# A twelve-stage transformer kernel: first cross attention overlapped, quantising and convolutions placed anew, and 32-column tiles for weighing

## The chip, the cores and the metric

One Trainium2 chip; the same program runs on its 8 cores, one item of the batch on each, with nothing exchanged. The metric is the device time in microseconds of the slowest core.

## The reference, cut to what matters

Each core has x of 128 tokens by 256 features and a context of the same shape, and passes x through four layers of self attention, cross attention and feed-forward, each on a layernorm of x and added to x. 16 heads everywhere.

```python
x = x + L0_attn(ln(x))           # elu+1 features, cumsum of phi(k)*v, times phi(q)/4, @Wo
x = x + L0_xattn(ln(x), ctx)     # 128 channels x 256 positions, head width 8: softmax over 256, masked
x = x + L0_ffn(ln(x))            # silu gate, hidden 1024
x = x + L1_attn(ln(x))           # causal softmax attention, head width 16, @Wo + bo
x = x + L1_xattn(ln(x), ctx)     # as above with int8-rounded x, wq, output and wp
x = x + L1_ffn(ln(x))            # block-of-32 rounding (MX) of x, of the inner values and of 3 weights 1024x256
x = x + L2_attn(ln(x))           # rotary softmax attention
x = x + L2_xattn(ln(x), ctx)     # one head, masked memory readout
x = x + L2_ffn(ln(x))            # top-2 of 8 experts as low-rank additions to a shared gated FFN
x = x + L3_attn(ln(x))           # grouped keys, alibi, window mask
x = x + L3_xattn(ctx, ctx, ln(x))# long convolution of k_i*v_j (16 heads, kernel 256 long) plus D*k*v, times q
x = x + L3_ffn(ln(x))            # ternary weights
```

The softmax of the large attentions is written as exp(scores - max), weighed values and a sum of the same exponentials, then a division. The convolutions of L3_xattn need only the context, and the rounding of the weights of L1_ffn needs only the weights, so either can run anywhere before its use.

## The kernel before, in words

All five engines run hand-written programs: `tensor_program`, `scalar_program`, `vector_program`, `gpsimd_program`, `sync_program`. Each is strictly in order; the order of the calls at the end of each function is the schedule. Waits are on counters that `inc` and `at` name. There is no planner.

**Stages.** The twelve stages follow one another. The end of a stage is `down` (matmuls into bank 3, which hold the residual), then `norm` on VectorE (L1109 to L1118, with the power -0.5 done by `rstd_of` on GpSimd, L1578), then `features` on TensorE (two transposes, L314), copies by ScalarE (L894), and the projections of the next stage.

**Matmuls.** All go through `mm` (L293), so rows carry the tile names. A matmul in f32 is two instructions in the trace. `warm(bank, n)` issues n matmuls of identb with 512 columns whose result nobody reads; FILL sets how many there are ahead of each stage.

**First cross attention (L0x).** `l0x_rows` puts biases and the mask into banks with matmuls of two partitions and 256 columns. q and k are split into a high and a low part (`split_k`, `split_q`, ScalarE copies `high_k`, `high_q`). The rows of scores are computed in four groups of four banks, VectorE takes their maxima (16 reductions, L1175), and only behind the last of them TensorE transposes all maxima (L462); ScalarE and VectorE split the result into `nm` (`max_hi`, `max_lo`, L1149). After that come eight groups g: `scores` (transposed scores, 25 partitions in four strips), `less_max` (matmuls of nm and pick), exponentials on ScalarE (L951), `weigh`, four matmuls over 256 columns with 64 columns of `v64` that hold the values of one head and a 1 for the sum. Between them four `mx_weight` turns. Then `l0x_sums` copies the sums to other partitions (L933), and `l0x_out` divides (L1183, L1185, four L1188, L1191).

**Quantising (MX).** 12 pieces i of the weights of L1F, three matrices of four. VectorE makes the block maxima (`mx_blocks`, L1298, ahead of the first piece of a matrix) and four operations (`mx_weight`, L1319 to L1326); GpSimd adds and subtracts (L1583, L1585) into one of two buffers `mxq`, which it may write only when TensorE has transposed piece i-2; TensorE transposes (L678), ScalarE copies out. Pieces 0 to 4 are in L0x, 5 and 6 in L0F, 7 to 9 in L1, 10 and 11 in L1x. `q8_weight` rounds the two weights of L1x (in L1, one ahead of `max_lo`).

**Large attentions (L1, L2, L3, and L1x with other tiles).** `seed`, `scores` (f32, 16 to 32 partitions, four strips side by side, 64 instructions), `maxima` (L1200), transposing of the maxima (L508), `max_hi`/`max_lo`, 16 matmuls nm,pick, exponentials (L962), then for L1, L2 and L3 16 matmuls of 128 columns of `v128` by 128 columns of E. v128 holds zeros, ones and the values; GpSimd clears it in `values_frame` (L1594, L1597) ahead of each of them, ScalarE fills it in four copies. `normalise` divides halves of 64 partitions, two reciprocals and two products for each half (L1210, L1213).

**Convolutions.** `conv_diagonal` adds D to the Toeplitz tiles on VectorE (16 operations, L1447, in L1), GpSimd makes `kv` (L1632, in L1x), `conv(g)` is 24 matmul instructions over 64 columns, with a copy of ScalarE (L991): conv(0) to conv(2) in L1F, conv(3) in L2x.

## Time and profile before

| | |
|---|---|
| time, median of 3 runs | 298.02 us (297.92 to 298.77) |
| time of the profiled execution | 298.08 us |
| span of its slowest core (core 1) | 296.2 us |
| spans of the 8 cores | 290.0 to 296.2 us |
| share of the full TensorE clock granted to core 1 | 0.885 |
| busy: PE / DVE / ACT / POOL | 259.9 / 175.6 / 69.3 / 68.0 us |
| instructions: PE / DVE / ACT / POOL | 1738 / 344 / 154 / 80 |

All times of the trace are us from the start of the span of core 1. PE is TensorE, PEld its weight loads, DVE VectorE, ACT ScalarE, POOL GpSimd. A busy PE includes the warm matmuls, so its 88% of the span is no measure of useful work. In a timeline row stand the start, the length from the first start to the last end, engine, line and operation, output and inputs with their sizes, the count, and in brackets the idle time of the engine ahead of it with its releaser.

### The profile page before, as it was taken

Reading aid. Unit: us, or ns where it says so; the run is one execution under the profiler, and the core shown is the slowest. Engines: PE = TensorE matmul, PEld = TensorE weight load, DVE = VectorE, ACT = ScalarE, POOL = GpSimd, SP = SyncE. Lnnn points to the kernel's source line nnn. Section 1 sums busy time; section 2 is a strip of 40 time slices with the busy share of each in tenths; the row PEclk is TensorE's granted clock in tenths of the full one; section 3 lists DMA queues with packets and bytes.
Section 4 is the critical chain, followed back from the end, with each engine's and each line's share of the span. In section 5 each row is a group of like instructions: output and inputs, shape, how many; then the busy total and the mean of one; then the engine's idle time right before and its main releaser. Section 6 shows DMA issues by size and latency. Waiting matters only on the chain.

```text
span 296.2 us, 4214 instructions; the slowest of 8 cores (290.0 to 296.2 us)
## 1 busy us (share of the span) xinstructions
PE 259.9 (88%) x1738; PEld 194.6 (66%) x1738; DVE 175.6 (59%) x344; ACT 69.3 (23%) x154; POOL 68.0 (23%) x80
## 2 busy tenths in 40 slices
PE   6996799998987679879889988987999999699686
PEld 4873365665956377658458566855899986386265
DVE  1548899928549997358358926163254642647812
ACT  2125043433212140312132200402131202130021
POOL 5010036530944600006602300000004403000600
PEclk9968557999999959997598799798999999959999
DMA  6999994009946600400000000023000000000000
GB/s 130 271 213 336 337 341 155 2 0 315 385 155 219 199 0 3 124 2 1 0 0 2 0 0 2 0 53 162 0 2 2 1 0 2 0 2 0 0 0 18
DMA packets 7674, 25.44 MB, mean 86 GB/s; under 512 B 1748, under 2 KB 5076, under 8 KB 6246
## 3 DMA queue, kind: packets, MB, share of 16 engines
q1 hardware_dynamic: 7656, 25.18, 26.5%
q8 instruction: 13, 0.21, 0.3%
q14 instruction: 5, 0.04, 0.0%
HBM read 25.05 MB, written 0.13 MB: 85 GB/s over the span
## 4 chain that ended last, share of the span: by engine, by line
PE 53%; DVE 24%; issue 12%; POOL 4%; ACT 3%; DMA 2%; SPq 0%; POOLq 0%; DVEq 0%; ACTq 0%
PE bank L293 51%; DVE ng L1200 2%; DVE ng L1175 2%; DVE mxw L1321 2%; DMA w<-in_w 2%; POOL E L1570 2%; DVE mxw L1323 1%; DVE mxw L1319 1%; DVE o L1210 1%; POOL rstd L1578 1%; DVE mxl L1268 1%; DVE h L1118 1%; DVE mxw L1326 1%; PE bank L678 1%; DVE mxb L1298 1%
## 5 line engine op out<-in xcount | busy, mean ns | idle before, releaser
L293 PE MATMUL bank<-identb 128*128 128x512 bf16 x189 | 54.5, 428 | 1.8 <-DVE ng L1200 1.7
L1578 POOL TENSOR_TENSOR rstd<-ve,mhalf 128x1 f32<-128x1 f32 x12 | 6.6, 550 | 125.4 <-DVE ve L1114 125.3
L293 PEld LDWEIGHTS bank<-identb 128*128 128x128 bf16 x189 | 18.8, 107 | 22.6 <-issue 6.2
L1583 POOL TENSOR_TENSOR mxw<-mxw 128x512 f32<-128x512 f32 x13 | 18.6, 1434 | 63.8 <-DVE mxw L1326 52.9
L293 PE MATMUL bank<-hT,w 128*128 128x128 f32 x172 | 22.2, 290 | 3.2 <-ACT hT L894 1.8
L293 PEld LDWEIGHTS bank<-hT,w 128*128 128x128 f32 x172 | 21.1, 203 | 4.6 <-issue 2.4
L293 PE MATMUL bank<-nm,pick 64*128 64x128 f32 (+1 forms) x96 | 18.5, 353 | 4.7 <-DVE nm L1149 4.7
L293 PEld LDWEIGHTS bank<-nm,pick 64*128 64x128 f32 x96 | 16.4, 256 | 8.1 <-DVE nm L1149 7.4
L894 ACT COPY hT<-bank 128x128 f32<-128x128 f32 x22 | 4.8, 269 | 61.1 <-PE bank L314 61.1
L1200 DVE TENSOR_REDUCE ng<-bank 128x4 f32<-128x512 f32 x16 | 9.9, 682 | 14.6 <-PE bank L293 14.6
L293 PE MATMUL bank<-w2f,mxT 128*64 128x256 f32 x64 | 18.4, 441 | 0.0
L1210 DVE RECIPROCAL o<-bank 64x128 f32<-64x128 f32 x12 | 10.6, 922 | 11.5 <-PE bank L293 11.4
L1585 POOL TENSOR_TENSOR mxq<-mxw 128x512 bf16<-128x512 f32 x12 | 16.6, 1383 | 0.9
L293 PEld LDWEIGHTS bank<-mxraw 128*128 128x128 f32 x96 | 13.7, 223 | 1.1 <-ACT w0f L991 0.8
L293 PE MATMUL bank<-mxraw 128*128 128x64 f32 x96 | 13.8, 306 | 0.7 <-ACT w0f L991 0.7
L293 PEld LDWEIGHTS bank<-w2f,mxT 128*64 128x64 f32 x64 | 9.4, 157 | 6.3 <-issue 2.8
L1321 DVE TENSOR_TENSOR mxw<-mxraw,mxb 128x512 f32<-128x512 f32 x12 | 13.6, 1130 | 0.0
L1110 DVE BATCH_NORM_STATS2 stats<-bank 128x6 f32<-128x256 f32 x8 | 3.5, 432 | 16.2 <-PE bank L293 16.2
L293 PE MATMUL bank<-w1x,w2f 128*128 128x128 f32 x112 | 12.7, 275 | 0.0
L293 PEld LDWEIGHTS bank<-w1x,w2f 128*128 128x128 f32 x112 | 12.6, 192 | 0.0
L1323 DVE SCALAR_TENSOR_TENSOR mxw<-mxw,mxb 128x512 f32<-128x512 f32 x12 | 12.5, 1040 | 0.0
L962 ACT ACTIVATE E<-bank 128x512 f32<-128x512 f32 x16 | 8.9, 600 | 8.3 <-PE bank L293 8.3
(255 smaller groups left out, 461.8 us busy)
## 6 DMA issues: line engine op xcount, KB each, us to landing
w2f<-in_w2f SPq DMA_DIRECT2D x1, 4104.0 KB, 17.7
mxraw<-in_mx SPq DMA_DIRECT2D x3, 1024.0 KB, 21.0
w0f<-in_w0f SPq DMA_DIRECT2D x3, 1024.0 KB, 16.8
w<-in_t SPq DMA_DIRECT2D x3, 768.0 KB, 4.6
w<-in_w SPq DMA_DIRECT2D x1, 2048.0 KB, 27.9
w0f<-in_w2f SPq DMA_DIRECT2D x1, 2048.0 KB, 7.8
mxraw<-in_ssm SPq DMA_DIRECT2D x1, 2048.0 KB, 9.6
w<-in_w SPq DMA_DIRECT2D x4, 256.0 KB, 5.4
```

The lines of the kernel that those rows point to most:

```text
L293: return e.matmul(out, lhsT, rhs, start=start, stop=stop, skip_group_check=True)
L894: e.copy(hT[:, c, :], psum[4 * c][:, 0:128]).then_inc(*inc("hT", L, c))
L962: e.activation(head_view(E[:, :], L, r), psum[4 + r][:, :].rearrange("p (a b w) -> p a b w", a=2, b=2), ACT.Exp, scale=0.25).then_inc(*inc ...
L1175: e.tensor_reduce(ng[:, o_:o_ + 5:4], psum[4 * (g % 2) + r][:, :].rearrange("p (c s) -> p c s", c=2), AX, ALU.max, negate=True).then_inc(* ...
L1200: e.tensor_reduce(head_view(ng[:, 0:16], L, r)[:, :, :, 0], psum[r][:, :].rearrange("p (a b w) -> p a b w", a=2, b=2), AX, ALU.max, negate ...
L1210: e.reciprocal(o[mine, c * 128:c * 128 + 128], u[other, c, :]).then_inc(*inc("rec", L, a, c))
L1321: e.tensor_tensor(u3, s3, hi, ALU.min).then_inc(*inc("mxu", *key, 1))
L1323: e.scalar_tensor_tensor(out=c3, in0=c3, scalar=kc, in1=a, op0=ALU.mult, op1=ALU.max).then_inc(*inc("mxu", *key, 2))
L1570: e.tensor_tensor(pd[:, s, :, :], y5[:, c, s, :, :], qv[:, s, :].unsqueeze(2).broadcast_to([128, 8, 8, 8]), ALU.mult).then_inc(*inc("pq", ...
L1578: e.tensor_tensor(rstd[:, :], ve[:, :], mhalf[:, :], ALU.pow).then_inc(*inc("rstd", L))
L1583: e.tensor_tensor(u, u, c, ALU.add).then_inc(*inc("mxp", *key))
L1585: e.tensor_tensor(dst, u, c, ALU.subtract).then_inc(*inc("mxo", *key))
```

## The change: what it does, and the diff

**L0x.** The heads are placed in the q/k tiles in another order (`_thrice`). The key bias no longer comes by matmul: `split_k` adds it in two operations of 256 columns in place of one of 512, and ScalarE makes high_k in two. Only the mask is seeded, by bf16 matmuls of one partition. `most(g)` (the row scores) goes first through one half cp of the heads and both token halves, then through the other; the maxima are transposed in two turns (`turn_max(0)`, `turn_max(1)`) into two tiles nm0x. The transposed scores, subtraction and exponentials of half 0 stand between the row scores of half 1. There are four units u with four banks each. `weigh(u)` is 32 instructions for 16 matmuls over 256 columns, each with 32 weight columns and with the output in one of four strips of 32 partitions: eight with values (v32), eight with ones (ones32), whose sums lie on the partitions of their values. The sum copies go; the output is one product of 128 partitions.

**L1, L2, L3.** Weighing uses 32-column tiles of `vslot` and `ones16`: 32 matmuls (64 instructions) for 16, the four heads of a group in four strips. `normalise` is one reciprocal and one product of 128x128 for each half. values_frame goes; vslot is cleared once at the start; v_copy is one ScalarE operation. Wv's and Wo's heads are permuted on the host, as is the order of pick.

**Order.** MX pieces 0, 1 now in L0x, 2, 3 in L0F, 4 to 7 in L1, 8 to 10 in L1x, 11 in L1F; q8_weight(0) behind max_lo of L1, q8_weight(1) in L1x. conv_diagonal in L2 behind max_lo, kv on GpSimd behind rstd of L2, all four conv in L2x and around it. FILL of L2x and L2F from 7 to 1.

On TensorE the transposes of pieces 2 and 3 stand ahead of the residual of L0F, that of piece 4 in L1 where 7 was, those of 5, 6, 7 and q8_weight(0) behind the down of L1, those of 8, 9, 10 and q8_weight(1) behind the weighing of L1x, that of 11 behind the gate and up matmuls of L1F. In L2x conv(0) comes first, conv(1) ahead of the transposing of the exponentials, conv(2) and conv(3) last. GpSimd's order is: pieces 0, 1, rstd of L0F, pieces 2, 3, rstd of L1, pieces 4 to 7, rstd of L1x, pieces 8 to 10, rstd of L1F, piece 11, the first inner half of L1F, rstd of L2, kv, rstd of L2x. On SyncE the loads of w3 and w2f wait for weigh(3) in place of weigh(7); the convolution table is still loaded once piece 7 is out.

```diff
-        FILL = {..., "L2x": 7, "L2F": 7, ...}
+        FILL = {..., "L2x": 1, "L2F": 1, ...}
+        MAXB = [(0, 1, 2, 3), (4, 5, 6, 7), (0, 1, 2, 3), (0, 1, 2, 0)]
+        EXPB = [(5, 6, 7, 4), (5, 6, 7, 4), (1, 2, 5, 6), (7, 4, 0, 1)]
+        MXBANK = {1: 1, 2: 1, 3: 2, 4: 0}
@@ tensor_program, l0x_rows @@
-                    mm(..., two("l0xk", c * 128, 128), two("sm"), start=c % 2 == 0)
+                    mm(..., at24, masked, start=c % 2 == 0)
@@ tensor_program, l0x @@
+                def turn_max(cp):
+                    bk = take(4 - 4 * cp, "maxlo0", cp)
+                    warm(bk, FILL_MAXIMA["L0x"])
+                    for r in range(4):
+                        w.wait_ge(*at("negmax0", 2 * cp + 1, r))
+                    for tc in range(2):
+                        o_ = tc * 16 + 8 * cp
+                        i = e.transpose(bk[0:8, tc * 128:tc * 128 + 128], ng[:, o_:o_ + 8], ident[:, :])
+                def weigh(u):
+                    cp, s = u // 2, u % 2
+                    for k in range(2):
+                        for c in range(2):
+                            for r in range(4):
+                                hd, cc = 4 * r + 2 * cp + c, 2 * cp + c
+                                w.wait_ge(*at("exp0", u, r))
+                                lhsT = ones32[:, cc * 32:cc * 32 + 32] if k else v32[:, (s * H + hd) * 32:(s * H + hd) * 32 + 32]
+                                i = mm(psum[3][SLOT * r:SLOT * r + 32, k * 256:k * 256 + 256], lhsT, E0[:, s, hd, :],
+                                       start=u + k + c == 0, stop=u == 3 and c == 1)
+                for g in range(3):
+                    most(g, range(4))
+                turn_max(0)
+                scores(0, range(3))
+                less_max(0, range(3))
+                scores(0, (3,))
+                less_max(0, (3,))
+                most(3, (0, 1))
+                scores(1, (0,))
+                less_max(1, (0,))
+                most(3, (2,))
+                scores(1, (1, 2))
+                less_max(1, (1, 2))
+                most(3, (3,))
+                scores(1, (3,))
+                less_max(1, (3,))
+                weigh(0)
+                turn_max(1)
+                scores(2, range(4))
+                less_max(2, range(4))
+                scores(3, range(3))
+                less_max(3, range(3))
+                weigh(1)
+                scores(3, (3,))
+                less_max(3, (3,))
+                weigh(2)
+                weigh(3)
@@ tensor_program, softmax_values @@
-                            i = mm(bk[:, a // 2 * 128:...], v128[L][:, hd * 128:hd * 128 + 128],
-                                   E[:, hd * 128:hd * 128 + 128], start=n % 2 + k == 0, stop=True)
+                        for k in range(2):
+                            for c in range(4):
+                                n_ = 4 * r + c
+                                lhsT = ones16[:, 32 * b:32 * b + 32] if k else vslot[:, 32 * n_:32 * n_ + 32]
+                                i = mm(bk[32 * c:32 * c + 32, k * 128:k * 128 + 128], lhsT, E[:, n_ * 128:n_ * 128 + 128],
+                                       start=b + k == 0, stop=b == 1)
@@ tensor_program, calls @@
             l1x_kv()
-            mx_weight(4)
+            for i in range(2):
+                mx_weight(i)
             l0f()
-            for i in range(5, 7):
-                mx_weight(i)
             l1()
-            for i in range(8, 10):
-                mx_weight(i)
-            for n in range(2):
-                q8_weight(n)
+            for i in range(5, 8):
+                mx_weight(i)
+            q8_weight(0)
             l1x()
             l1f()
@@ vector_program @@
             def l0x():
+                split_k(1)
+                for c in range(2):
+                    split_q(c)
+                most(0, range(2))
+                for c in range(2, 4):
+                    split_q(c)
+                most(0, range(2, 4))
+                most(1, range(4))
+                most(2, (0,))
+                max_lo0(0)
+                most(2, range(1, 4))
+                most(3, range(4))
+                max_lo0(1)
             def l0x_out():
-                for a in range(4):
-                    e.tensor_tensor(o[place(a), :], psum[1][place(a), ...], q8t[place(a), :], ALU.mult)
+                e.tensor_tensor(o[:, :], psum[3][:, 0:256], q8t[:, :], ALU.mult)
             def normalise(L):
                 for a in range(2):
                     w.wait_ge(*at("pv", L, a))
-                    for c in range(2):
-                        e.reciprocal(o[mine, c * 128:c * 128 + 128], u[other, c, :])
-                    for c in range(2):
-                        e.tensor_tensor(oT[mine, c, :], u[mine, c, :], o[mine, c * 128:c * 128 + 128], ALU.mult)
+                    e.reciprocal(o[:, a * 128:a * 128 + 128], psum[1 + a][:, 128:256])
+                    e.tensor_tensor(oT[:, a, :], psum[1 + a][:, 0:128], o[:, a * 128:a * 128 + 128], ALU.mult)
@@ vector_program, calls @@
             l0x()
+            mx_blocks(0)
-            for i in range(5):
+            for i in range(2):
                 mx_weight(i)
             l0x_out()
             norm("L0F", x[:, :], "x", "L0x")
-            mx_weight(5)
-            mx_weight(6)
+            for i in range(2, 4):
+                mx_weight(i)
             ...
+            mx_blocks(1)
             norm_sum("L1")
-            for i in range(7, 9):
+            for i in range(4, 6):
                 mx_weight(i)
             k_copy("L1", 2)
-            mx_weight(9)
+            mx_weight(6)
             maxima("L1")
-            q8_weight(0)
             max_lo("L1")
-            q8_weight(1)
-            conv_diagonal()
+            q8_weight(0)
+            mx_weight(7)
             normalise("L1")
             norm_sum("L1x")
             q8(h[:, :], "q")
+            mx_blocks(2)
+            mx_weight(8)
             maxima("L1x")
             max_lo("L1x")
-            for i in range(10, 12):
+            q8_weight(1)
+            for i in range(9, 11):
                 mx_weight(i)
             normalise_l1x()
             ...
             mx_out(gq[:, 0:256], 0, 8, ("h",))
+            mx_weight(11)
             ...
             max_lo("L2")
+            conv_diagonal()
             normalise("L2")
```

## Rows read from the trace of the kernel before

**Rows 1.** The page, part 4: shares of the chain that ended last.

```profile
PE 53%; DVE 24%; issue 12%; POOL 4%; ACT 3%; DMA 2%; SPq 0%; POOLq 0%; DVEq 0%; ACTq 0%
```

**Rows 2.** Timeline, L0x up to the split of the maxima.

```profile
12.36 2.43 PE L293 MATMUL bank<-tables 2*128 2x256 f32 x8
...
25.28 9.65 DVE L1175 TENSOR_REDUCE ng<-bank 128x2 f32<-128x512 f32 x16
...
36.20 0.41 DVE L1149 TENSOR_TENSOR nm<-bank,nm 16x256 fp32r<-16x256 f32 x1 [1.28 <-ACT nm L916]
```

**Rows 3.** Timeline, L0x, subtraction to the features of L0F.

```profile
43.85 1.22 PE L293 MATMUL bank<-nm,pick 64*128 64x256 f32 x4
...
51.92 0.73 PE L293 MATMUL bank<-nm,pick 64*128 64x256 f32 x4
...
52.91 1.94 PE L293 MATMUL bank<-w2f,mxT 128*64 128x256 f32 x8
...
61.37 3.67 PE L293 MATMUL bank<-w2f,mxT 128*64 128x256 f32 x16
...
72.41 0.44 PE L314 MATMUL bank<-ident,h 128*128 128x128 f32 x2 [0.67 <-DVE h L1118]
```

**Rows 4.** Stretches: us; busy of PE, PEld, DVE, ACT, POOL; PEclk, DMA, GB/s.

```profile
43.10:48.20 5.10, 5.10 (x19) 3.06 (x18) 5.10 (x5) 1.09 (x2) 3.71 (x4) 0.55 0.83 301
...
53.00:61.00 8.00, 8.00 (x44) 4.82 (x44) 7.22 (x14) 4.24 (x8) 3.73 (x4) 1.00 0.00 0
...
188.30:193.60 5.30, 5.30 (x35) 5.19 (x34) 1.77 (x2) 0.56 (x2) 0.00 (x0) 0.74 0.01 3
```

**Rows 5.** Timeline: an MX operation of VectorE alone, and beside GpSimd's.

```profile
40.15 0.69 DVE L1321 TENSOR_TENSOR mxw<-mxraw,mxb 128x512 f32<-128x512 f32 x1
...
42.12 1.38 POOL L1583 TENSOR_TENSOR mxw<-mxw 128x512 f32<-128x512 f32 x1 [21.39 <-DVE mxw L1326]
...
42.29 1.76 DVE L1321 TENSOR_TENSOR mxw<-mxraw,mxb 128x512 f32<-128x512 f32 x1
```

**Rows 6.** Timeline, L1: maxima, subtraction, conv_diagonal, down.

```profile
99.96 2.47 DVE L1200 TENSOR_REDUCE ng<-bank 128x4 f32<-128x512 f32 x4
...
105.22 3.67 PE L293 MATMUL bank<-nm,pick 64*128 64x128 f32 x16 [1.50 <-DVE nm L1149]
...
107.63 4.29 DVE L1447 SCALAR_TENSOR_TENSOR mxraw<-x,mxraw 128x128 f32<-128x128 f32 x16
...
115.77 1.69 PE L293 MATMUL bank<-identb 128*128 128x512 bf16 x7
...
117.48 1.13 PE L293 MATMUL bank<-w,oT 128*128 128x256 f32 x4
```

**Rows 7.** Timeline, L1x: transposes ahead of projections, and of the output.

```profile
123.97 0.38 PE L314 MATMUL bank<-ident,q8t 128*128 128x128 f32 x2
...
145.31 0.63 PE L544 MATMUL bank<-ident,q8t 128*128 128x128 f32 x2
```

**Rows 8.** Timeline, L1F: convolution; VectorE beside GpSimd's clearing.

```profile
156.37 2.79 PE L293 MATMUL bank<-mxraw 128*128 128x64 f32 x24
...
162.33 2.97 DVE L1268 TENSOR_SCALAR mxl<-mxs 128x16 f32<-128x16 f32 x1
```

**Rows 9.** Timeline, L2: scores, subtraction, reciprocals, down; last row L3.

```profile
181.18 1.17 PE L293 MATMUL bank<-kT,qT 32*128 32x128 f32 x32 [0.70 <-ACT w1x L977]
...
185.85 2.06 PE L293 MATMUL bank<-nm,pick 64*128 64x128 f32 x16 [0.23 <-DVE nm L1149]
...
191.80 1.77 DVE L1210 RECIPROCAL o<-bank 64x128 f32<-64x128 f32 x2 [6.00 <-PE bank L293]
...
196.26 1.13 PE L293 MATMUL bank<-w,oT 128*128 128x256 f32 x4 [0.76 <-DVE oT L1213]
...
271.63 1.13 PE L293 MATMUL bank<-w,oT 128*128 128x256 f32 x4
```

**Rows 10.** Timeline: the transposes ahead of L2F.

```profile
208.07 0.41 PE L314 MATMUL bank<-ident,h 128*128 128x128 f32 x2
```

More of the change, by code:

```diff
@@ L146, in bias @@
             return row[:, at0 + o:at0 + (size if n is None else o + n)]
-        def two(name, o=0, n=None):
-            at0, size = ROW[name]
-            return rows2[:, at0 + o:at0 + (size if n is None else o + n)]
-        srow, one, one128 = bias("sm"), ones[64:65, :], ones[64:65, 0:128]
+        one, one128 = ones[64:65, :], ones[64:65, 0:128]
+        at24, masked = bias("at24").bitcast(BF), bias("masked").bitcast(BF)
         w0 = sb("w0", 2048 + 1152)
@@ L281, in build @@
         AFTER = {p: L for p, L in zip(STAGES, STAGES[1:])}
-        FILL = {"L0x": 4, "L0F": 8, "L1": 7, "L1x": 10, "L2": 7, "L2x": 7, "L2F": 7, "L3": 7, "L3q": 4, "L3x": 7, "L3F": 8}
+        FILL = {"L0x": 4, "L0F": 8, "L1": 7, "L1x": 10, "L2": 7, "L2x": 1, "L2F": 1, "L3": 7, "L3q": 4, "L3x": 7, "L3F": 8}
         FILL_MAXIMA = {"L0x": 4, "L1": 5, "L1x": 4, "L2": 4, "L3": 5}
@@ L416, in l0x, with scores @@
                                 i.then_inc(*inc("rows0", g, r))
-                def group(g):
-                    return g // 4, g // 2 % 2, g % 2, 2 + 2 * (g % 3)
-                def scores(g):
-                    s, cp, rp, b = group(g)
-                    for k in range(2):
-                        take(b + k, "exp0", g, k)
+                def scores(u, rs):
+                    cp, s = u // 2, u % 2
+                    for r in rs:
+                        take(EXPB[u][r], "exp0", u, r)
@@ L457, in l0x @@
-                scores(0)
-                bk = take(0, "maxlo", "L0x")
-                warm(bk, FILL_MAXIMA["L0x"])
-                w.wait_ge(*at("negmax0", 3, 3))
-                for tc in range(2):
-                    i = e.transpose(bk[0:16, tc * 128:tc * 128 + 128], ng[:, tc * 16:tc * 16 + 16], ident[:, :])
-                i.then_inc(*inc("maxT", "L0x"))
-                scores(1)
-                scores(2)
-                for g in range(3):
-                    less_max(g)
-                take(1, "o", "L0x")
@@ L574, in l1 @@
                 softmax_values("L1")
-                down("L1", "l1o", [("oT", "L1", 1, c) for c in range(2)], oT, l1o)
+                down("L1", "l1o", [("oT", "L1", c) for c in range(2)], oT, l1o)
             def l1x_kv():
@@ L629, in l2 @@
                 softmax_values("L2")
-                down("L2", None, [("oT", "L2", 1, c) for c in range(2)], oT, l2o)
+                down("L2", None, [("oT", "L2", c) for c in range(2)], oT, l2o)
             def l3():
@@ L647, in l3 @@
                 softmax_values("L3")
-                down("L3", "l3o", [("oT", "L3", 1, c) for c in range(2)], oT, l3o)
+                down("L3", "l3o", [("oT", "L3", c) for c in range(2)], oT, l3o)
             def l0f():
@@ L697, in l1f @@
                         i.then_inc(*inc("mxg", half, n))
-                for g in range(1, 3):
-                    conv(g)
+                mx_weight(11)
                 for half in range(2):
@@ L1590, in mx_weight @@
                 mx_out(mxq[i % 2][:, :], i, 16, ("w", *MXW[i]))
-            def values_frame(L):
-                e.memset(v128[L], 0.0).then_inc(*inc("zeros", L))
-                w.wait_ge(*at("zeros", L))
-                for a in range(4):
-                    e.memset(four(v128[L], a, 1), 1.0).then_inc(*inc("ones", L))
             e.memset(ones[:, :], 1.0).then_inc(*inc("ones", "all"))
```

389 lines of the change are left out of this document (185 added, 204 removed).

## The prediction

> **What bounds the kernel now.** I read the page's chain first: 53% of the span lies on TensorE, 24% on VectorE [rows 1]. The spans of the cores differ little, so no one core has a trouble of its own. Then I went through the timeline of core 1 stage by stage, since the kernel is a chain of twelve stages and a share of the whole span says little; last, granted clocks by stretch.
>
> In L0x the reader sees three phases. VectorE takes 16 maxima without a pause, 9.65 us from 25.28 [rows 2], while TensorE waits. Only then is the split of the maxima done, at 36.61. From there to 65.04 TensorE works without a gap through eight subtractions and eight weighings [rows 3]. A weighing of four matmuls is eight instructions in 1.94 us, so 0.24 us each; ScalarE is busy 4.24 of 8 us there and no bound [rows 4]. TensorE ran at half clock for most of the time up to 48.2 and at full clock from 53 to 61 [rows 4].
>
> In L1, L2 and L3 the path from the subtraction to `down` is 12.3 us (105.22 to 117.48) and 10.4 us (185.85 to 196.26) [rows 6, 9]. It holds some 5 us of weighing [rows 4], two pairs of reciprocals at 1.77 us a pair [rows 9] and TensorE's fill.
>
> **L0x, to the features of L0F: -12.1 us.** The seeding loses 2.43 us at about half clock [rows 2] and gains some 0.85; 1.2 us of that reaches the first maximum, the rest waits for VectorE's linear attention. Two 0.45 us splits of q move behind the first two maxima. So they begin near 25.28 - 1.2 - 0.9 = 23.2. Eight of 16 maxima (4.8 us) and those splits give 28.9; from the last maximum to the split nm it was 36.61 - 34.93 = 1.7 us [rows 2], so subtraction can begin at 30.6, not 36.7.
>
> From there TensorE has four units. At full clock a unit is 1.4 us of subtraction (two rows of 0.73 [rows 3]), 0.7 of scores and a weighing; at half clock 2.45 (two of 1.22) and 0.8. The weighing in four column strips isn't in the trace. It has 32 instructions of 0.21 us of columns (the row: 0.24 with its overhead). If strips do not overlap, a unit is 6.8 us; if four run at once, 1.7. The nearest row is the scores, four strips of partitions: 32 instructions of 128 columns in 1.17 us, 37 ns each [rows 9], where one after the other they would be 107. That is a gain of almost three with the issuing in it. For twice the columns I take 60 ns, so 1.9 us, at half clock 3.4. The last row scores and second turn of the maxima add 1.5 to 2.9 us (0.8 more when cold). All of it is 18.2 us at full clock, 30.3 at half.
>
> The Trainium skill ("TensorE: Matmul & The Clock Gate", Part 3, "Measured speedup vs the span model") gives 2.38 times for three column strips. Scaled to four strips that is 3.2 times, an estimate by which a weighing is 2.1 us in place of 1.9 and the sum below comes out about 1.5 us longer. No run here shows two adjacent strips of columns.
>
> Before, the clock stayed low for some 11 us of unbroken work from 36.7 on [rows 4]. Taking the same: half clock to 41.6 does 36% of the work, the rest takes 11.6 us, so the weighing ends near 53.2 instead of 65.04: -11.9.
>
> TensorE then needed 72.41 - 65.04 - 0.67 (its wait for h) = 6.7 us for the keys of L1x, one MX transpose and the fill [rows 3]; one transpose more makes 7.2. Features of L0F: 60.3, for 72.41. VectorE is just under cover: split of the second maxima near 43.5, block maxima 3.2 (four reductions of one size with L1's, 2.47 [rows 6], and four short ones), a piece alone 2.1 (four operations, three like the 0.69 row at a 0.6 pitch), a piece beside GpSimd 4.3 (two of them 1.76 [rows 5]), output 3.1 (a reciprocal of 256 columns, by 1.77 for two of 128 [rows 9], and three of some 0.42), norm 2.0, so 58.3. If this cover goes, each us of VectorE costs one. The sum copies and three products of 32 partitions go from the output; TensorE hides that gain. All initial loads are in by 53 (DMA share 0.00 [rows 4]), and the weights of L0F and L1 are among the earlier of them.
>
> **L0F and up to L1's features: 0.** TensorE now waits for GpSimd's piece 3 ahead of the residual, about 1.4 us; the two transposes behind `down` go, and with them as much ahead of L1's fill. The third block maxima (3.2 us) fit VectorE's gap before `down`; without it they would cost 3.
>
> **L1: -6.2.** Two pieces stand ahead of k's copy as before (one beside GpSimd), so maxima begin only 0.7 us sooner (99.96 [rows 6]). q8_weight(0) leaves the way: 102.43 to 105.22 was 2.8 us, now about 1.0, so -2.5 together. With no pause the 16 subtractions should take L2's 2.06 and not 3.67 [rows 6, 9]: -1.6. Weighing: 64 instructions, 2.4 us at 37 ns; but in L2 the clock was 0.74 of full over this stretch [rows 4], so I take 3.4, with full serial work (6.8 or more) as the other bound. Behind it, one reciprocal and product a half put VectorE (2.3 us after the first half) under TensorE's residual, bias and fill (about 2.7, of which the seven warm matmuls are 1.69 [rows 6]). So from weighing to `down` it is 6.1 where it was 8.2 (L2: 188.3 to 196.26, 8.0 [rows 4, 9]): -2.1. VectorE has q8_weight(0) and piece 7 ahead of the division, 4.6 us from the split; they end about with the weighing. Conv_diagonal's 4.29 us [rows 6] go.
>
> **L1x: +5.3.** GpSimd may write piece 7 only when TensorE has transposed piece 5, which now stands behind L1's `down`; rstd of L1x and TensorE's own q8_weight(0), bias and fill queue behind it. That moves the features (123.97 [rows 7]) by +2.1. Then VectorE has q8_weight(1), piece 9 and piece 10, 2.5 + 2.1 + 4.3 us, behind the split; GpSimd ends piece 10 2.7 us later (two of 1.38 [rows 5]); TensorE transposes it and q8_weight(1) ahead of a fill at half clock, so the output's transposes (145.31 [rows 7]) move by another 3.2. Block maxima 2 and piece 8 are hidden by the scores.
>
> **L1F: 0.** The clearing of v128 held VectorE 2.97 us for a 0.17 us operation [rows 8]: about -1.7. Piece 11 on GpSimd costs +0.8. Three convolutions go that VectorE hid; TensorE is then idle between and may enter L2 at half clock: +0.9, a guess between 0 and 5.
>
> **L2: -2.6.** Weighing from 188.3 to 191.7, residual and fill 2.0, `down` at 193.7 for 196.26 [rows 9]. Conv_diagonal ends at 190.1, just as the first half is weighed. **L2x: +3.4.** Four convolutions, 24 instructions each in 2.79 us [rows 8], where there was one, and 12 warm matmuls less. conv(0) puts the features 0.7 later, conv(1) the readout 1.4 more, conv(2) and (3), 5.6 us, end at 211.3, so L2F's transposes at 211.5 for 208.07 [rows 10]. kv's two GpSimd operations are done in L2's projections, ahead of the one operation that they could hold. **L3: -1.8**, as L2 with the bias; `down` was at 271.63 [rows 9]. Clearing of v128 there was covered by projections.
>
> **Sum:** -12.1 + 0 - 6.2 + 5.3 + 0 - 2.6 + 3.4 - 1.8 = -14.0. The profiled execution took 298.08 us, span 296.2; that gives 284.1. The median is 298.02, the same.
>
> **Rivals.**
> *Early clock.* Denser work in L0x raises the clock from 30.6 on: the weighing ends at 48.8, but VectorE then ends at 54 and TensorE at 56, so -4.3; some of L1x's fill runs warm too: 278. For it: the kernel at 53 to 61 held full clock with such a mix. Against: 11 cold us before.
> *More given back by quantising.* Features of L1x at half clock (+2), L2's projections cold (+2), VectorE late in L0x (+2): 290. For it: 1.76 in place of 0.69 whenever GpSimd works [rows 5], and pieces now in L1F.
> *Two at a time.* If only two strips overlap, L0x's weighings cost +8 and the three attentions +2 each: 298, no change.
> *Serial strips: slower.* Each matmul still streams all 128 partitions of E, unlike the scores, whose strips share them out. With no overlap L0x weighs for 34 us in place of 9 (+25) and the attentions +5 each: 324. It decides in `weigh` and `softmax_values`, and turns the sign when fewer than about two strips overlap. The row for partitions speaks against it, no row excludes it.
> *The change doing less than it says:* the overlap in L0x needs ready banks. Bank 0 of `most(3)` r 3 waits for r 0 of the same group; worth about 1 us only, within the range.
>
> **How the numbers follow.** Forecast 0.50 (own range 279 to 289), early clock 0.17, more given back 0.17, two at a time 0.08, serial 0.06, another small net 0.02. The number is the likeliest case's, 284. 276 to 293 takes in the first three and leaves out some 0.18. A measurement of this kernel tells 0.3% (0.9 us) from no change: faster 0.88 (the first three and half of the fourth), same 0.03, slower 0.09.
>
> **What would show it.** Right: in L0x, ng rows in two runs of eight with exponentials between; 32 weighing instructions in 1.9 us at full clock; weighing's end at 51 to 55; L1's `down` 6 us earlier relative to its features; POOL piece 7 behind L1's `down` with rstd behind it; L2x 3 us longer. Wrong: instructions with 32 weight columns over 80 ns each in L1 to L3; clock 0.5 through all of L0x (weighing's end near 61); VectorE the releaser of L0F's features; L1x not longer.

## The result, and the profile after

The kernel after takes **282.69 us** in the median of four runs (280.11 to 285.2) where the one before, on the same chip, takes 297.97 (297.46 to 298.77): 15.3 us less; the ratio is **0.9445 (95% interval 0.940 to 0.949)**. The forecast was 284.0 with a range of 276 to 293. The profiled execution is the fastest of the four (280.11 us, span 278.3 on core 3, spans 275.4 to 278.3), so its trace shows 17.9 us less span than that of before and not 15.3. In some executions of some kernels here one die ran at a much lower clock than the other, and these are left out of the times given; ratios also leave out an execution more than 1.5% above its kernel's fastest, here the one of 285.2, so that 0.9445 is a little under the ratio of the two medians.

On the page's chain TensorE now holds 58% for 53%, VectorE 16% for 24% [rows 1].

L0x, timeline of core 3 (columns as in [rows 2]):

```profile
12.62 0.59 PE L267 MATMUL bank<-tables 1*128 1x256 bf16 x4
...
15.19 0.42 DVE L1485 TENSOR_TENSOR x<-x,bank 128x256 f32<-128x256 f32 x1 [1.28 <-PE bank L267]
...
22.56 4.26 DVE L1163 TENSOR_REDUCE ng<-bank 128x2 f32<-128x512 f32 x7
...
27.91 1.65 PE L267 MATMUL bank<-nm,pick 64*128 64x256 f32 x6 [0.23 <-DVE nm L1168]
...
36.95 1.93 PE L267 MATMUL bank<-w2f,mxT 128*32 128x256 f32 x16
...
42.97 0.41 DVE L1168 TENSOR_TENSOR nm<-bank,nm 8x256 fp32r<-8x256 f32 x1 [6.37 <-ACT nm L935]
...
50.24 1.07 PE L267 MATMUL bank<-w2f,mxT 128*32 128x256 f32 x16
...
54.04 1.76 DVE L1189 RECIPROCAL q8t<-bank 128x256 f32<-128x256 f32 x1 [0.93 <-PE bank L267]
...
60.66 0.38 PE L288 MATMUL bank<-ident,h 128*128 128x128 f32 x2
```

Stretches of the same core (columns as in [rows 4]):

```profile
27.90:40.50 12.60, 12.59 (x66) 8.41 (x66) 4.54 (x7) 4.45 (x8) 0.00 (x0) 0.50 1.00 332
43.00:49.40 6.40, 5.96 (x53) 3.66 (x53) 6.26 (x15) 3.54 (x7) 0.51 (x1) 0.73 0.62 200
50.20:54.00 3.80, 3.80 (x66) 2.15 (x66) 2.91 (x3) 0.60 (x1) 2.49 (x3) 1.00 0.00 0
```

The subtraction begins at 27.91 (36.7 before), but TensorE then runs at half clock for 14 us, to 42.0 (the first stretch shows 12.6 us of it). The last two weighings, at full clock, are 64 instructions from 50.24 to some 53.7: 54 ns each, where a strip by itself would need 213. So all four strips run at once. (`mxT` and `wpT` in these rows are the names under which the trace has the two kinds of weights, values and ones; `E,tables` is the same in L1 to L3.)

L1 (first five rows), then L1x and one row of L1F:

```profile
77.69 3.12 POOL L1588 TENSOR_TENSOR mxw<-mxw 128x512 f32<-128x512 f32 x1 [2.86 <-DVE mxw L1324]
...
82.20 0.40 PE L672 MATMUL bank<-identb,mxq 128*128 128x128 bf16 x4 [1.29 <-POOL mxq L1590]
...
89.91 2.00 PE L267 MATMUL bank<-nm,pick 64*128 64x128 f32 x16 [0.23 <-DVE nm L1139]
...
92.38 1.96 PE L267 MATMUL bank<-E,tables 128*32 128x128 f32 x64
...
97.04 1.03 PE L267 MATMUL bank<-w,oT 128*128 128x256 f32 x4
...
98.37 1.26 POOL L1588 TENSOR_TENSOR mxw<-mxw 128x512 f32<-128x512 f32 x1 [9.10 <-PE bank L672]
...
100.94 0.55 POOL L1583 TENSOR_TENSOR rstd<-ve,mhalf 128x1 f32<-128x1 f32 x1
...
102.97 3.92 PE L267 MATMUL bank<-identb 128*128 128x512 bf16 x10
...
106.68 0.52 PE L288 MATMUL bank<-ident,q8t 128*128 128x128 f32 x2
...
127.58 0.59 PE L672 MATMUL bank<-identb,mxq 128*128 128x128 bf16 x4 [1.55 <-POOL mxq L1590]
...
128.82 2.90 PE L267 MATMUL bank<-identb 128*128 128x512 bf16 x8
...
131.55 0.38 PE L535 MATMUL bank<-ident,q8t 128*128 128x128 f32 x2
...
144.39 0.69 DVE L1263 TENSOR_REDUCE mxs<-gated 128x16 f32<-128x512 f32 x1 [1.61 <-POOL mxq L1590]
```

From subtraction to `down` it is 7.13 us for 12.26 [rows 6]. At 98.37 GpSimd begins piece 7, released by TensorE's transposes behind `down`, and rstd stands behind it, as the prediction has it. At 127.58 to 131.55 stand piece 10 and the cold fill ahead of the output.

L2, L2x and L3:

```profile
171.15 2.00 PE L267 MATMUL bank<-nm,pick 64*128 64x128 f32 x16 [0.23 <-DVE nm L1139]
...
173.62 1.96 PE L267 MATMUL bank<-E,tables 128*32 128x128 f32 x64
...
177.55 1.03 PE L267 MATMUL bank<-w,oT 128*128 128x256 f32 x4
...
186.29 5.47 PE L267 MATMUL bank<-mxraw 128*128 128x64 f32 x48
...
191.81 0.38 PE L288 MATMUL bank<-ident,h 128*128 128x128 f32 x2
...
243.22 0.28 DVE L1139 TENSOR_TENSOR nm<-bank,nm 16x128 fp32r<-16x128 f32 x1
...
243.56 3.67 PE L267 MATMUL bank<-nm,pick 64*128 64x128 f32 x16 [2.52 <-DVE nm L1139]
...
253.83 1.03 PE L267 MATMUL bank<-w,oT 128*128 128x256 f32 x4
```

**Stage by stage, over all cores.** The slowest core is not the same one in the two profiles, and cores differ by a cold stretch here or there. So I also read each core by the start of `norm`'s first row (BATCH_NORM_STATS2) in each stage, took the length from one to the next, and the median of the eight cores, in us (L3F, behind the last such row, has no column):

| stage | L0 | L0x | L0F | L1 | L1x | L1F | L2 | L2x | L2F | L3 | L3x |
|---|---|---|---|---|---|---|---|---|---|---|---|
| before | 15.5 | 49.1 | 14.2 | 33.5 | 29.9 | 22.6 | 26.3 | 7.0 | 38.9 | 29.5 | 9.5 |
| after | 12.8 | 40.8 | 15.7 | 24.8 | 36.0 | 22.6 | 21.9 | 8.4 | 39.9 | 27.9 | 9.5 |
| no_overlap | 11.9 | 35.2 | 17.0 | 25.3 | 36.0 | 22.7 | 21.9 | 8.5 | 39.9 | 27.9 | 9.5 |
| best_again | 12.3 | 36.2 | 15.7 | 25.3 | 31.2 | 23.2 | 21.9 | 7.5 | 37.2 | 22.4 | 9.5 |

(The last two rows belong to experiments.) The differences of the first two rows sum to -15.7, close to the 15.3 us between the median times and so the better account of them than core 3 against core 1.

### The profile page after: what moved, and what is told of

It is laid out like the page before. It is cut to its first block, busy times and chain, and to the rows that moved or that the text cites. A ratio compares the mean times of both kernels' runs of the same rounds, so it can differ in the third digit from the quotient of the medians.

```text
span 278.3 us, 4458 instructions; the slowest of 8 cores (275.4 to 278.3 us)
## 1 busy us (share of the span) xinstructions
PE 236.8 (85%) x1880; PEld 176.0 (63%) x1880; DVE 159.4 (57%) x332; ACT 68.1 (24%) x144; POOL 63.5 (23%) x63
## 3 DMA queue, kind: packets, MB, share of 16 engines
q1 hardware_dynamic: 7654, 25.17, 28.7%
## 4 chain that ended last, share of the span: by engine, by line
PE 58%; DVE 16%; issue 13%; POOL 7%; ACT 2%; DMA 2%; SPq 0%; POOLq 0%; DVEq 0%; ACTq 0%
PE bank L267 55%; DVE ng L1204 3%; POOL mxw L1588 2%; POOL mxq L1590 2%; DVE ng L1163 2%; DMA w<-in_w 2%; POOL E L1575 2%; DVE h L1108 1%; DVE mxw L1319 1%; POOL rstd L1583 1%; PE bank L672 1%; ACT hT L885 1%; DVE stats L1100 1%; DVE mxw L1317 1%; DVE mxw L1324 1%
## 5 line engine op out<-in xcount | busy, mean ns | idle before, releaser
L267 PE MATMUL bank<-identb 128*128 128x512 bf16 x173 | 49.8, 426 | 1.5 <-DVE ng L1204 1.5
L1588 POOL TENSOR_TENSOR mxw<-mxw 128x512 f32<-128x512 f32 x13 | 22.1, 1701 | 75.8 <-DVE mxw L1324 62.0
L267 PEld LDWEIGHTS bank<-identb 128*128 128x128 bf16 x173 | 17.1, 106 | 21.6 <-issue 7.2
L267 PE MATMUL bank<-nm,pick 64*128 64x128 f32 (+1 forms) x96 | 17.9, 337 | 3.9 <-DVE nm L1139 3.2
L267 PEld LDWEIGHTS bank<-nm,pick 64*128 64x128 f32 x96 | 15.1, 234 | 7.5 <-DVE nm L1139 5.2
L1163 DVE TENSOR_REDUCE ng<-bank 128x2 f32<-128x512 f32 x16 | 10.1, 682 | 4.8 <-PE bank L267 4.8
L267 PEld LDWEIGHTS bank<-w1x,w2f 128*128 128x128 f32 x112 | 12.6, 192 | 0.0
L672 PE MATMUL bank<-identb,mxq 128*128 128x128 bf16 x48 | 5.2, 247 | 7.3 <-POOL mxq L1590 6.0
L267 PEld LDWEIGHTS bank<-mxraw 128*128 128x128 f32 x96 | 11.1, 192 | 0.1
L267 PE MATMUL bank<-mxraw 128*128 128x64 f32 x96 | 11.0, 273 | 0.0
L944 ACT ACTIVATE w2f<-bank 128x512 f32<-128x512 f32 x16 | 8.6, 608 | 9.7 <-PE bank L267 9.7
L1319 DVE TENSOR_TENSOR mxw<-mxraw,mxb 128x512 f32<-128x512 f32 x12 | 10.3, 862 | 0.0
L1648 POOL TENSOR_TENSOR E<-E,w1x 128x512 f32<-128x512 f32 (+1 forms) x4 | 4.5, 1133 | 23.5 <-ACT E L988 23.5
```

Source lines behind the costliest of these rows:

```text
L267: return e.matmul(out, lhsT, rhs, start=start, stop=stop, skip_group_check=True)
L672: i_ = e.transpose(bb[:, to:to + 128], mxq[i % 2][:, q * 128:q * 128 + 128], identb[:, :])
L944: e.activation(E0[:, u % 2, hd:hd + 2, :], psum[EXPB[u][r]][:, :].rearrange("p (c t) -> p c t", c=2), ACT.Exp, scale=8 ** -0.5).then_inc(* ...
L1163: e.tensor_reduce(ng[:, o_:o_ + 2], psum[MAXB[g][r]][:, :].rearrange("p (c s) -> p c s", c=2), AX, ALU.max, negate=True).then_inc(*inc("ne ...
L1319: e.tensor_tensor(u3, s3, hi, ALU.min).then_inc(*inc("mxu", *key, 1))
L1588: e.tensor_tensor(u, u, c, ALU.add).then_inc(*inc("mxp", *key))
```

## The experiments

All but the last two start from the kernel after, with one thing changed.

**Is it the strips, and how must they alternate?** Four kernels. In three the weighing loops are turned, with the same results. The fourth weighs everything four times, which leaves the quotient as it is.

```diff
# l0x_one_strip (l0x_two_strips: strips 0, 1 in turn, then 2, 3)
-                    for k in range(2):
-                        for c in range(2):
-                            for r in range(4):
+                    for r in range(4):
+                        for k in range(2):
+                            for c in range(2):
# attn_one_strip, in softmax_values
-                        for k in range(2):
-                            for c in range(4):
+                        for c in range(4):
+                            for k in range(2):
# attn_sixteen
+                        for c, k in [(c, k) for c in range(4) for _ in range(4) for k in range(2)]:
```

> L0x's weighing with the loops turned (head group r outermost), so that the eight instructions of one strip of 32 partitions stand together; the same 128 instructions and results. Theory (strips run side by side only where neighbouring instructions go to different strips): 32 instructions take 6.8 us at full clock in place of 1.73, so 17 us or more are added; 300 to 306 us. Rival (an instruction with 32 weight columns is short whatever its neighbour): 54 ns each as before, 283 us.

> L0x's weighing with strips 0 and 1 in turn, then 2 and 3; the same 128 instructions. Theory (as many run at once as different strips stand side by side): two at a time, 107 ns an instruction at full clock, 3.4 us a unit, +7 us in all, 290 us. Rival (alternating at all is enough): 54 ns, 283 us.

> L1, L2 and L3 with the four instructions of one strip together (both values and both sums of a head), four strips one after the other. Theory: 64 instructions take 6.8 us in place of 1.96 in each of the three, +4.9 less what VectorE hides of the first half, so +12 to +15: 295 to 298 us. Rival (instruction bound, 31 ns each whatever the order): 283 us.

> L1, L2 and L3 weigh each head four times over (values and sums both four times, so the quotient stays), with the 16 instructions of one strip together: 256 instructions in place of 64. l0x_one_strip (8 together) ran two strips at a time and attn_one_strip (4 together) ran four. Theory (TensorE starts instructions of another strip while about four of the present one still wait, and no more): a new strip begins when 12 of 16 are done, so 256 x 107 ns x 12/16 = 20.5 us an attention at full clock, +18.5 in each, near 338 us. Rival 1 (strips overlap however long the runs are): 256 x 31 ns = 7.9 us, 301 us. Rival 2 (only direct neighbours overlap): 27.4 us, 358 us.

Measured in the profiled executions: 293.7 us, 290.3, 285.3 and 344.6. The forecasts of time were 300 to 306, 290, 295 to 298 and 338. The forecasts of 290 and 338 came near, the other two did not. The first theory, that only direct neighbours in different strips overlap, **fell**. TensorE's timeline at the end of L0x in l0x_one_strip (core 0), where in the program four mxT instructions and then four wpT instructions of a strip stand together:

```profile
61.65 0.38 PE L267 MATMUL bank<-w2f,wpT 128*32 128x256 f32 x1
61.65 0.40 PE L267 MATMUL bank<-w2f,mxT 128*32 128x256 f32 x1
61.86 0.38 PE L267 MATMUL bank<-w2f,wpT 128*32 128x256 f32 x1
61.89 0.38 PE L267 MATMUL bank<-w2f,mxT 128*32 128x256 f32 x1
62.08 0.38 PE L267 MATMUL bank<-w2f,wpT 128*32 128x256 f32 x1
62.11 0.38 PE L267 MATMUL bank<-w2f,mxT 128*32 128x256 f32 x1
62.29 0.38 PE L267 MATMUL bank<-w2f,wpT 128*32 128x256 f32 x1
62.32 0.38 PE L267 MATMUL bank<-w2f,mxT 128*32 128x256 f32 x1
62.54 1.03 PE L267 MATMUL bank<-w2f,wpT 128*32 128x256 f32 x4
```

The last four instructions of one strip (wpT) run beside the first four of the next (mxT), 0.21 us a pair; only the last four of all stand alone. With 8 instructions of a strip together the last two units, 64 instructions, take 8.0 us (55.4 to 63.4), 125 ns each; alternating it was 54, and serial it would be the 213 of one pair. The L2 row of attn_one_strip (core 6; 4 together) and the L1 row of attn_sixteen (core 3; 16 together, 4 times the instructions):

```profile
170.62 2.02 PE L267 MATMUL bank<-E,tables 128*32 128x128 f32 x64
```

```profile
92.36 22.03 PE L267 MATMUL bank<-E,tables 128*32 128x128 f32 x256
```

32 and 86 ns where alternating is 31 and serial 107. With runs of 4, 8 and 16 the share of the serial time is 0.30, 0.59 and 0.80. All three fit one picture: the next strip starts while three to four instructions of the present one still wait (with three, 13/16 is 0.81 and 5/8 is 0.63; with four, 0.75 and 0.50, and the ends stand alone). It is a picture of these runs, not a rule that they prove. l0x_two_strips hit its 290 by luck. Its last 64 instructions took 4.4 us (69 ns each), not 107 ns each, and L0x is only 1.2 us longer on the median core. The 290 is its slowest core, 5, which ran cold in L1 and L1x (28.7 and 39.0 us for 24.8 and 36.0). attn_one_strip cost nothing in the weighing. Its 285.3 against 282.7 is cores that went cold in L1 (29.2 us on two of them) or in L1x and L1F; its fastest core has 275.2 us where the kernel after has 275.4.

**Is the overlap worth its place?** All 16 maxima first, then both turns, then four units; strips kept.

```diff
-                for g in range(3):
+                for g in range(4):
                     most(g, range(4))
                 turn_max(0)
+                turn_max(1)
...
+        EXPB = [(5, 6, 7, 4), (1, 2, 0, 5), (6, 7, 4, 1), (2, 0, 5, 6)]
```

> In L0x all 16 maxima come first, then both turns, then the four units; strips of columns kept, banks of the units placed so that two units can stand ahead of the exponentials. The overlap alone undone. Theory (VectorE's second eight maxima were hidden, at about 4.8 us, but TensorE's cold stretch of 11 us hides part of it): weighing ends 3 to 5 us later than 53.9, 286 to 288 us. Rival (the clock is what sets the end, the work being one unbroken run in either order): within 1 us of 283. Rival 2 (TensorE without the small waits between row scores and subtraction is as fast): 281 us.

Measured 281.28 us (279.8 to 282.6), ratio to before 0.945 (0.938 to 0.953): undoing the overlap loses nothing, so the theory of 286 to 288 us fell. The cores show more: the median span is 273.5 us where the kernel after has 277.0, and L0x is 5.6 us **shorter** (table). Stretches of core 7, first no_overlap, then the kernel after:

```profile
core 7: us, PE busy (x) PEld busy (x) DVE busy (x) ACT busy (x) POOL busy (x), PEclk, DMA share, GB/s
...
32.00:40.00 8.00, 7.93 (x108) 5.65 (x112) 7.53 (x15) 6.37 (x13) 1.67 (x2) 1.00 1.03 310
```

```profile
27.00:35.00 8.00, 7.77 (x35) 5.70 (x34) 4.64 (x8) 3.13 (x6) 0.00 (x0) 0.50 0.98 324
35.00:41.00 6.00, 6.00 (x42) 3.27 (x41) 0.69 (x1) 1.68 (x3) 0.00 (x0) 0.50 0.99 278
```

Without the overlap the units begin later (32.3 for 28.5 on core 7), but at full clock from the first one on: 13.4 us to the end of the weighing, where the overlapped kernel needs 23.8 (28.5 to 52.3), the last row scores and the second turn of the maxima included. It is 13.4 us on seven of the eight cores; core 5, where the clock was 0.50 once more from 37.3 to 40.4, needs 15.1. TensorE is as busy in either kernel. That the order sets the clock is shown; through what is only argued: ahead of it no_overlap was idle for 4 us, transposed the maxima among eight filling matmuls and then took its units in blocks of eight to sixteen matmuls, while the overlapped one alternates row scores, scores and subtraction by twos. The slowest core hid the gain: core 3 (278.0) did L1's subtraction at half clock, which core 3 of the kernel after did not.

**Can filling save the overlapped order?** Twelve filling matmuls where TensorE waited for the first maxima.

```diff
+                        if g in (1, 2) and r == 0:
+                            warm(banks[r], 8 if g == 1 else 4)
```

> L0x of the changed kernel with 8 filling matmuls ahead of the row scores of group 1 and 4 ahead of group 2, in banks that are free, where TensorE waited for VectorE's maxima (idle 21 to 26 us). The idea comes from no_overlap, whose stretch from 32 us on ran at full clock while the changed kernel's ran at half from 27.9 to 40.5 and mostly below full to 49.4. Theory A (TensorE's idle time at 21 to 26 is what lowers the clock at 27.9): full clock through, weighing ends near 48 in place of 53.9, features of L0F at 55 to 56, spans 4 us shorter. Theory B (the thin, often waiting mix of row scores, scores and subtraction from 28 on does not earn the full clock): no change, 283 us.

Measured 282.3 us (280.1 to 283.6), no change in time; L0x is 38.0 us for 40.8 in the median core. On core 7 the clock was 0.76 and 0.75 in the two stretches (26 to 33, 33 to 40) that had 0.50. L1x is 0.8 us longer in the median core, and two cores took 29.2 us for L1, so the slowest core shows nothing of the gain. So idle time ahead is part of the cause and not all of it: the features came at 54.2 to 56.0 on seven cores, as A has it, but not at full clock through.

**What did the early stages of L0 gain from?** Eight f32 instructions more ahead of the mask's seeding.

```diff
+                    if c % 2 == 0:
+                        for _ in range(2):
+                            mm(bk[:, 0:256], one128, bias("l0o"), start=True)
```

> The changed kernel with eight instructions more ahead of the mask's seeding in L0x (four f32 matmuls of one partition by 256 columns into the banks that the seeding then starts anew), about what the kernel before had there. In the kernel before five of eight cores added x at 18 to 19 us and ran at half clock from 13 or 14 on, three at 14.9 to 15.2 us at full clock; in the changed kernel all stand at 14 to 16.4. Theory (the long seeding is what some cores go cold behind): x is added at 18 us or later on some cores, and 1.2 to 1.9 us later on the others; time up by 2 to 4 us, 285 to 287. Rival (the cores differ for another reason): all cores 1 to 1.9 us later, 284.

Measured 285.7 us, in the profiled execution. On seven of eight cores x is added 2.5 to 5.1 us later than in the kernel after, on core 3 not. Core 1, timeline:

```profile
14.56 2.08 PE L267 MATMUL bank<-ctok,w 128*128 128x256 f32 x4
...
18.03 0.42 DVE L1488 TENSOR_TENSOR x<-x,bank 128x256 f32<-128x256 f32 x1 [4.46 <-PE bank L267]
```

The keys' four instructions, 2.08 us here, take 1.03 at full clock (17.83 on the same core). It is what five of eight cores of the kernel before had, and no core of the kernel after. So the theory held: of the 2.7 us that L0 gained in the median core, some 0.7 is work (the fastest cores: 12.0 us before, 11.4 after); the rest is a cold stretch that the shorter seeding avoids.

**Two of the waits that the change made.**

```diff
# piece7_behind, GpSimd; TensorE and ScalarE take piece 7 behind L1x's projection of q
-            for i in range(4, 8):
+            for i in range(4, 7):
                 mx_weight(i)
             rstd_of("L1x")
-            for i in range(8, 11):
+            for i in range(7, 11):
# conv_spread: half of conv(0) ahead of L2's down, conv(3) ahead of L3's features
```

> GpSimd takes rstd of L1x ahead of piece 7, and TensorE transposes piece 7 behind the projection of q in L1x in place of ahead of its features. Theory (rstd queued behind piece 7 and the transposes behind it make the stretch from the statistics to the features of L1x 8.6 us in place of 5.3): that stretch is 5.3 to 6 us, piece 7 is hidden beside the scores, 2 to 3 us less in all, 280 us. Rival (the fill of ten cold matmuls, 3.9 us, sets the features anyway): 7.5 us or more, under 1 us gained.

> Convolutions in the gaps that the trace of the changed kernel shows: half of conv(0) in place of L2's seven filling matmuls ahead of down (+1 us there at most), its other half and half of conv(1) behind down, the rest of conv(1) ahead of the exponentials' transpose, conv(2) behind the readout, conv(3) in place of the seven filling matmuls of L3. Theory (conv(0), conv(1) and conv(3) put L2x's features 0.4, its readout 1.1 and L2F's transposes 2.8 us later, since TensorE has nothing else to wait for there): L2x 3 to 4 us shorter, L3's features 1.5 later, L2's down up to 0.9 later; 1 to 2 us less in all, 281 us. Rival (all of it is displaced, not removed): 283.

piece7_behind: 279.9 us (278.5 to 282.7), ratio 0.939 (0.931 to 0.947). L1x is 32.7 us for 36.0 on the median core, and core 0 reads 4.9 us from the statistics (96.54) to the features (101.43) in place of 8.6; the fill now takes 2.33 us and not 3.92. The queue behind piece 7 is shown, and with the cold fill it cost 3.3 us.

conv_spread: 283.4 us, ratio 0.953 (0.947 to 0.960), no gain. L2x was 1.0 and L2F 2.7 us shorter as foretold, but L3 went from 27.9 to 33.4. Core 0, L3:

```profile
220.66 0.43 DVE L1104 BATCH_NORM_STATS2 stats<-bank 128x6 f32<-128x256 f32 x1 [3.17 <-PE bank L267]
221.87 3.93 PE L267 MATMUL bank<-mxraw 128*128 128x64 f32 x24
...
225.59 0.63 PE L288 MATMUL bank<-ident,h 128*128 128x128 f32 x2
```

The convolution that I put at 2.79 took 3.93 us, the features came 2.2 us later and not 1.5, and the projections behind them ran cold: the clock was 1.00 up to 221.8, 0.71 over the convolution and 0.50 from 225.8 to 228. So a convolution in place of the filling matmuls cost the clock here. Why is not shown: in L2x of the kernel after two of them held 1.00 (186.29).

**A wait that both kernels have.** VectorE rounds a weight of L3F ahead of `max_lo("L3")` while TensorE waits 2.52 us for it (243.56 above).

```diff
             k_copy("L3", 2, 128)
+            ternary(1)
+            ternary(2)
             maxima("L3")
-            ternary(1)
             max_lo("L3")
-            ternary(2)
```

> VectorE rounds the two ternary weights of L3F ahead of L3's maxima (where it waits 6.3 us for TensorE) in place of one ahead of max_lo and one behind it. Both kernels have it so; in both TensorE waits 2.5 us for VectorE's split in L3 and then subtracts at half clock (3.67 us in place of 2.0). Theory: 2.3 us of the wait go and 1.7 of the clock, 4 us less, 279 us. Rival (the maxima come later by as much, since 6.1 us do not fit into the gap): 0 to 1 us less.

Measured 277.7 us (277.2 to 278.6), ratio 0.933 (0.927 to 0.940). Core 0:

```profile
235.71 2.49 DVE L1204 TENSOR_REDUCE ng<-bank 128x4 f32<-128x512 f32 x4 [0.44 <-PE bank L267]
...
239.19 2.01 PE L267 MATMUL bank<-nm,pick 64*128 64x128 f32 x16 [0.23 <-DVE nm L1139]
```

The roundings fit with 0.44 us to spare, wait and cold subtraction are gone, L3 is 24.1 us for 27.9 and the theory held. (The weighing behind it still took 3.08 us, at a clock of 0.63.)

**All together.** no_overlap, piece7_behind and ternary_early; conv(3) in halves, one in place of the filling ahead of L3's `down`, one behind it; half of conv(0) in place of the filling ahead of L2's `down`, and conv(1) in halves; four filling matmuls less ahead of L0F and six less ahead of L3x; L1x's output transposed ahead of piece 10 and without eight filling matmuls; piece 1 transposed between L0F's features and its projections; in L1F the inner values start in the buffer that piece 11 does not use.

```diff
+                elif L == "L3":
+                    conv(3, (0, 1))
...
-        FILL_DOWN = {"L1": 7, "L1x": 8, ...}
+        FILL_DOWN = {"L1": 7, "L1x": 0, ...}
...
-                mx(gated[:, half * 512:half * 512 + 512], 16, 3, 7.5, ("i", half), 1 + half)
+                mx(gated[:, half * 512:half * 512 + 512], 16, 3, 7.5, ("i", half), half)
```

> A version meant to beat both: L0x in the order of no_overlap (7 us earlier features of L0F on each core, of which L0F gives 1 to 2 back), piece 7 behind L1x's projection (-3.3), the ternary weights of L3 in VectorE's gap (-3.7), inner values of L1F in the other buffer first (so that VectorE need not wait for piece 11, -1.6), conv(3) in halves around L3's down and half of conv(0) ahead of L2's (-3 in L2x and L2F), L1x's output transposed ahead of piece 10 without its eight filling matmuls (-2.4), piece 1 transposed between L0F's features and its projections (-1). Sum -18 on a core; forecast 264 to 267 us if no core goes cold where it did not before. If the shorter stages leave TensorE cold more often, 270.

> The version meant to beat both once more, unchanged, for an interval: of its six executions only one was undisturbed (266.33 us, spans 256.2 to 264.6). Half of its cores had the subtraction of L1 at half clock and were 6 to 8 us longer than the others. Forecast 266 us (265 to 268), 0.89 to 0.90 of the kernel before; if the cores that went cold do so only now and then, 262.

Measured 266.33 us in best, and 264.6 to 266.0 in four executions of best_again: ratio to before **0.893 (0.891 to 0.895)**, some 17 us below the kernel after. The table has the stages. Only L1F gained nothing: VectorE's wait for piece 11 went, but what followed ran at half clock and the stage is 0.6 us longer. In best_again L1 still is 29 us on two cores, 26.4 on one and some 25 on the others.

## Why the prediction was right, and where its steps were not

The total was right within 1.3 us of the median, with steps that missed both ways. In the two profiled executions (core 1 before, core 3 after):

**L0x, forecast -12.1, measured -11.75 (72.41 to 60.66).** The sum hides two misses of opposite sign; that they cancel is luck. First, the subtraction began at 27.91 where the forecast had 30.6. L0 gave 3.35 us (x added at 15.19, not 18.54), of which the prediction had 1.2, and seed_twice shows why: core 1 of the kernel before was one of the five with a cold stretch there. Second, from there to the end of the weighing it took 26 us where the forecast had 22.6 (30.6 to 53.2). The **step that failed** is "Taking the same": a cold stretch of 11 us, and with it that hiding eight maxima shortens L0x. The half clock lasted to 42.0, close to the 41.6 of the forecast, but over 14 us of work, and on core 3 it was there again from 45.6 to 48.6. The other seven cores had full clock from 39 to 41.5 on and took 23.6 to 23.8 us. The 11 us themselves were core 1's: on core 0 of the kernel before the subtraction began at 32.1 and full clock at 38.3. And no_overlap shows that the overlapped order is why the stretch is long: it costs 5.6 us on the median core.

The strips were rightly sized: 54 ns for 60 at full clock; at half clock 107, so 3.6 us for the first unit where I had taken 3.4. An estimate of their worth in L0x: 64 instructions of 0.24 us became 128 of 54 ns, so 15.4 us became 6.9, which is 8.5 us at full clock and about all of the 8.3 us by which the stage is shorter on the median core. The rival "early clock" did not come in this order; in no_overlap the full clock did come early, and that denser work brought it is argued.

The Trainium skill ("TensorE: Matmul & The Clock Gate", Part 3, "Measured speedup vs the span model") has 2.38 for three strips, from which I had estimated 3.2 for four; the trace has 213 over 54, so 3.9, and the measurement decides.

**L0F, forecast 0, measured -1.1** from features to features. The wait of 1.4 us for piece 3 did not come: GpSimd ended it at 68.44, half a us before TensorE's gate and up matmuls ended.

**L1, forecast -6.2, measured -7.7.** The way to the subtraction was as told (-2.45 for -2.5). The gain that was put too small is the weighing's: 1.96 us where I took 3.4, since the clock was full. That GpSimd would slow VectorE's piece was turned round: here GpSimd's operation took 3.12 us and VectorE's stayed at 0.68, so the wait moved to TensorE's transposes of piece 4 (82.20). The kernel before has such a row too (3.12 us, at 74.64), so "whenever GpSimd works" in the prediction's second rival reads more out of [rows 5] than its trace bears out.

**L1x, forecast +5.3, measured +6.1.** Both halves held, rstd behind piece 7 (+3.3 for +2.1; the fill of ten matmuls, which stood behind it, ran largely cold) and the output behind piece 10, q8_weight(1) and the cold fill (+3.5 from the features, for +3.2), of which the stretch from there to the next statistics gave 0.7 back (2.54 us for 3.21). piece7_behind confirms the first.

**L1F, 0 and 0.** But not for my reasons: VectorE waited 1.61 us for piece 11 where I had 0.8, and L2's projections were not cold, for which I had put +0.9.

**L2 and L2x, forecast -2.6 and +3.4, measured -4.3 (to `down`) and +2.4 (from there to L2F's transposes)**: again 1.96 us of weighing for 3.4, and the four convolutions displaced a us less than I had. **L3, -1.8 and -1.6**; there the weighing took 3.00 us, behind the subtraction at half clock.

The rivals of serial strips and of two at a time are ruled out by the rows themselves: 54 ns an instruction at full clock, where one at a time takes 213 and two at a time would take 107. "More given back by quantising" came in part and was outweighed by the clock in L1 and L2.

**Left open:** what makes single cores take L1's subtraction at half clock (up to 29.2 us for the stage in place of 24.8, on none to three of the eight cores, by kernel), and so why the four times of the kernel after spread over 5 us. It often decides which core is the slowest, and I changed nothing that isolates it. Open too is how L1's 8.7 us on the median core divide among strips, q8_weight and conv_diagonal: that is read from rows, and no run takes them apart.

## What to carry to other kernels

Narrow weights in four column strips cost 0.25 to 0.30 of the serial time in these runs, with up to four instructions in a row to one strip; with eight it was 0.59. Overlap that is bought by cutting TensorE's work into small waiting pieces can lose more clock than it hides, so compare the granted clock, not the busy share. And where a program runs on many cores, judge an edit by the median stage over cores as well: which core went cold where differed from run to run here, and the slowest core's time has that on top.

## What was unexpected of the hardware

- Matmuls of another strip start ahead of earlier ones of the present strip (l0x_one_strip, 61.65 to 62.32). The Trainium skill ("TensorE: Matmul & The Clock Gate", Part 3, "The mechanism") says that matmuls start and end in program order; the rows of this run show starts out of it.
- Eight short f32 instructions (seed_twice) made seven of eight cores go to half clock just behind them and lose 2.5 to 5.1 us.
- Where VectorE's piece and GpSimd's run side by side, now one is slowed and now the other: GpSimd's operation took 3.12 us for 1.26 with VectorE's at 0.68 (77.69), and VectorE's took 1.75 for 0.68 with GpSimd's at 1.33 (83.57). The trace of the kernel before has both forms as well (74.64 and 42.12). What decides between them is not shown.
